# Attention kernel: products of the second kind of unit computed one slot later, with one more probability buffer

## The edit

The products of a unit of kind 1 are issued one slot later, directly ahead of those of kind 2, so that a turn has eight places with products instead of twelve: slots 0, 3, 6, 9 hold kind 0, slots 2, 5, 8, 11 hold kinds 1 and 2, slots 1, 4, 7, 10 hold none. Kind 1 of the odd quarters gets a buffer of its own (`probs[3]`, 2048 float32 per partition), and the exponentials of kind 1 wait for the products of six units ago instead of three.

```diff
-        probs = [sb(f"probs{n}", [128, w], F32) for n, w in enumerate((2048, 2048, 1024))]
+        probs = [sb(f"probs{n}", [128, w], F32) for n, w in enumerate((2048, 2048, 1024, 2048))]
...
+        def buffer(unit):
+            hq, kind = divmod(unit, 3)
+            return 3 if kind == 1 and hq % 2 == 1 else kind
...
                 wait(pe, masked, b * MASKS + (4 * hq + (1, 3, 4)[kind]))
                 if kind == 0 and hq % 2 == 0:
                     wait(pe, pv_copied, b * 2 + hq // 2)
-                v, p = v_ones[ring], probs[kind][:, :]
+                v, p = v_ones[ring], probs[buffer(unit)][:, :]
...
                     if m:
                         maxima(it - 1, rm, 4 * slot)
-                    if b:
+                    if b and slot % 3 == 0:
+                        products(it - 2, rb, slot)
+                    if b and slot % 3 == 2:
+                        products(it - 2, rb, slot - 1)
                         products(it - 2, rb, slot)
                     if m:
                         maxima(it - 1, rm, 4 * slot + 1)
...
                     wait(act, score_ready, b * CHUNKS + (chunk + 1))
                     if n == 0:
-                        wait(act, pv_done, b * UNITS + (unit - 2))
-                    act.activation(probs[kind][:, 512 * n:512 * n + 512], score_ps[:, (ring + chunk) % 3],
+                        wait(act, pv_done, b * UNITS + (unit - (5 if kind == 1 else 2)))
+                    act.activation(probs[buffer(unit)][:, 512 * n:512 * n + 512], score_ps[:, (ring + chunk) % 3],
                                    ACT.Exp, scale=SCALE).then_inc(exp_done, 1)
...
                 apart(pool, b)
-                tiles = probs[kind][:, :].rearrange("p (ra i) -> p ra i", i=16 if kind == 2 else 32)
+                tiles = probs[buffer(unit)][:, :].rearrange("p (ra i) -> p ra i", i=16 if kind == 2 else 32)
```

## What the kernel has to compute

```python
def attention(x, Wc_down, Wq_up, Wkv_up, Wc_proj):      # x is the layernorm of the input
    latent = x @ Wc_down
    q = (latent @ Wq_up).reshape(Bsz, Tlen, 16, 8)
    kv = latent @ Wkv_up
    k, v = kv[..., :8], kv[..., 8:]
    att = einsum('bthd,bsd->bhts', q, k) / sqrt(8)
    att = softmax(where(causal, att, -inf), axis=-1)
    return einsum('bhts,bsd->bthd', att, v).reshape(Bsz, Tlen, 128) @ Wc_proj

def linear(x, ternary_weight, bias, act_scale):         # x is the layernorm of x + attention
    x_dq = clip(round(x / scale), -127, 127) * scale
    return x_dq @ (ternary_weight - 1).T + bias
x = x + attention(layernorm(x), ...)
x = x + linear(layernorm(x), ...)
```

## Where the time went without the edit

| | before |
|---|---|
| time, median of 3 runs | 674.93 us |
| profiled execution: its own time | 669.65 us |
| profiled execution: span | 667.9 us |
| mean granted TensorE clock | 0.97 |
| TensorE busy | 592.6 us (89%) |
| VectorE busy | 493.4 us (74%) |
| ScalarE busy | 444.4 us (67%) |
| GpSimd busy | 467.4 us (70%) |
| products (L397), 2048 matmuls, busy | 178.5 us |
| maxima (L422), 1024 matmuls, busy | 241.8 us |

### Profiler output for the unedited kernel

One profiled execution on the slowest core, in us unless ns is written; L12 is line 12 of the kernel. 1 busy time (PEld: TensorE's weight loads), 2 busy tenths in 40 slices (PEclk: granted clock), 3 DMA queues, 4 the chain that ended last, 5 costly groups with the idle time before them and its releaser, 6 DMA issues.

```text
span 667.9 us, 13588 instructions
## 1 busy us (share of the span) xinstructions
PE 592.6 (89%) x4808; PEld 320.5 (48%) x4808; DVE 493.4 (74%) x1245; ACT 444.4 (67%) x894; POOL 467.4 (70%) x657
## 2 busy tenths in 40 slices
PE   1458989999899999999999999899999999999960
PEld 0224445555455555555555555455555555554330
DVE  3157767888888888887888888687888887878123
ACT  2202677776778686777768687577768687767741
POOL 7511675869777786868697887668697876758652
PEclk9995999999999999999999999899999999999995
DMA  6323040412213141404132221304132221300100
GB/s 157 84 74 111 3 131 5 116 36 81 69 44 93 34 118 24 129 19 122 30 97 56 64 83 39 102 19 125 28 102 51 66 60 37 93 18 19 34 17 16
DMA packets 83892, 43.48 MB, mean 65 GB/s; under 512 B 30672, under 2 KB 83728, under 8 KB 83728
## 3 DMA queue, kind: packets, MB, share of 16 engines
q1 hardware_dynamic: 82752, 42.34, 24.4%
q10 hardware_dynamic: 1072, 0.27, 0.2%
HBM read 8.66 MB, written 4.19 MB: 19 GB/s over the span
## 4 chain that ended last, share of the span: by engine, by line
PE 42%; SPq 14%; POOL 14%; ACT 12%; issue 7%; DMA 5%; DVE 5%; POOLq 0%; ACTq 0%; DVEq 0%
PE pv_ps L397 14%; PE max_ps L422 11%; ACT probs L533 8%; SPq L285 7%; POOL probs L825 6%; PE score_ps L375 5%; DMA q_rows<-m_parts 4%; SPq L313 4%; DVE neg_max L636 2%; PE score_ps L378 2%; PE aux_ps L468 2%; PE aux_ps L457 2%; ACT xqT L602 1%; POOL kf L866 1%; PE score_ps L382 1%
## 5 line engine op out<-in xcount | busy, mean ns | idle before, releaser
L636 DVE TENSOR_REDUCE neg_max<-max_ps 128x1 f32<-128x352 f32 (+15 forms) x768 | 377.4, 525 | 115.0 <-PE max_ps L422 111.5
L533 ACT ACTIVATE probs<-score_ps 128x512 f32<-128x512 f32 x640 | 346.0, 604 | 120.3 <-PE score_ps L375 102.4
L825 POOL TENSOR_SCALAR_AFFINE_SELECT probs<-probs 128x512 f32<-128x512 f32 x256 | 278.1, 1102 | 132.4 <-ACT probs L533 132.3
L422 PE MATMUL max_ps<-k_max,q_rows 104*128 104x32 bf16 (+15 forms) x1024 | 241.8, 302 | 12.6 <-DMA q_rows<-q 6.6
L397 PE MATMUL pv_ps<-probs,v_ones 128*32 128x512 f32 (+3 forms) x2048 | 178.5, 443 | 11.5 <-ACT y_raw L559 5.2
L422 PEld LDWEIGHTS max_ps<-k_max,q_rows 104*128 104x128 bf16 x1024 | 121.8, 148 | 129.6 <-DVE neg_max L636 76.3
L375 PE MATMUL score_ps<-q_rows,k_rows 107*128 107x512 bf16 x256 | 88.0, 386 | 7.7 <-DMA q_rows<-m_parts 7.6
L397 PEld LDWEIGHTS pv_ps<-probs,v_ones 128*32 128x32 f32 x2048 | 47.9, 109 | 77.8 <-issue 59.1
L378 PE MATMUL score_ps<-q_rows,k_rows 107*128 107x384 bf16 x256 | 78.3, 331 | 2.3 <-ACT probs L533 2.2
L379 PE MATMUL score_ps<-q_rows,k_rows 107*128 107x128 bf16 x256 | 56.0, 219 | 0.0
L382 PE MATMUL score_ps<-q_rows,k_rows 107*128 107x256 bf16 x256 | 40.8, 273 | 0.5 <-ACT probs L533 0.2
(11 more groups left out here) (86 smaller groups left out, 550.0 us busy)
## 6 DMA issues: line engine op xcount, KB each, us to landing
q_rows<-q SPq DMA_DIRECT2D x144, 128.0 KB
xa<-in_L_attn_x_dram SPq DMA_DIRECT2D x16, 256.0 KB, 4.8
xr<-in_L_attn_x_dram SPq DMA_DIRECT2D x64, 64.0 KB, 2.4
out_dram<-o_sb SPq DMA_DIRECT2D x64, 64.0 KB, 2.1
k_max<-kf SPq DMA_DIRECT2D x16, 144.0 KB
k_max<-kf SPq DMA_DIRECT2D x16, 108.0 KB
q_rows<-one_hot SPq DMA_DIRECT2D x3, 512.0 KB, 6.7
q_rows<-m_parts SPq DMA_DIRECT2D x96, 8.0 KB, 2.8
```

Of the source, the lines that this page charges most:

```text
L422: s = pe.matmul(max_ps[:, k % 3, n * width:n * width + width], half[:, i:8 * T:NTILE], k_max[ring][0:K_MAX, n64, PAIR * second:PAIR * seco ...
L533: act.activation(probs[kind][:, 512 * n:512 * n + 512], score_ps[:, (ring + chunk) % 3], ACT.Exp, scale=SCALE).then_inc(exp_done, 1)
L636: dve.tensor_reduce(neg_max[:, p, tiles[0]:tiles[0] + n], src, AX_X, ALU.max, negate=True).then_inc(max_done, 1)
L825: pool.affine_select(out=v, in_=v, compare_op=ALU.is_ge, fill=0.0, base=0, pattern=[[0, 4], [1, TQ], [TQ, 8]], channel_multiplier=-1).then ...
```

## Expected

The prediction took TensorE's instruction order to bound the steady part. Savings of 10 to 16 us for places, plus 3 for masks, less 4 for VectorE and ScalarE, gave about 12 us off: 663 us, range 652 to 675 us.

## Measured

The edit cost 2.6% of the run time.

The changed kernel takes 687.4 us (median of 4 runs, 685.72 to 691.07) against 673.06 us for the kernel before, measured beside it. The ratio is 1.0265, with a 95% interval of 1.0224 to 1.0307: slower by 2.65%.

A forecast was written before the change was run, and what follows sets the result against it.

The forecast's parts named there:

- 0.15 to 0.25 us a place, 10 to 16 us in all: TensorE's price for each switch to four 32-column groups and back, beyond its work; 64 places removed over 16 batches.
- The 0.1 us added for going in: Estimated extra cost on TensorE between the end of a maximum's streaming and the products, raising 0.15 to 0.25 us a place.
- where TensorE sets the pace: Claim that nearly all of the 10 to 16 us saved falls in stretches bounded by TensorE's instruction order.
- The move evens the slots out: Kind 1's products leave slots 1, 4, 7 and 10, which all carry auxiliary matmuls; no separate size given.
- I count 3 us: Gain from TensorE's 14.4 us wait for masks ahead of products, as kind 1 has a slot more for its masks.
- I take back 4 us: Loss because VectorE gets no new maxima and ScalarE no new scores during a merged block of 1.4 us.
- The strongest way to the other side: 64 merged blocks drain the maxima queue, TensorE waits 0.4 us each: 10 us slower, about 685 us; slower by over 1%: 0.15.
- a busy share of 89%: TensorE's busy share of the span in the kernel before, given with the claim that its instruction order bounds the steady part.

## Afterwards

### Why the prediction failed

The kernel was forecast at 663 us, 12 us faster. It measured 687.4 us beside 673.06 us for the kernel before: 1.0265, slower.

**The main cause** is a wait that the moved products had covered. TensorE, ScalarE and GpSimd each work through a fixed order. In slot 7 ScalarE does two exponentials, then a layernorm that waits for a value from GpSimd, then two more exponentials. The products of unit 7 were TensorE's work while ScalarE was held there. The change moved them one slot on, so TensorE ran into the wait, and then did the products after it instead of during it. TensorE's wait for exponentials ahead of kind 1's scores rose from 2.2 to 18.5 us over the span. With ScalarE's layernorm behind its exponentials the changed kernel took 677.54 us, 1.0051 of the kernel before instead of 1.0265: half of the loss went by the profiled spans, four fifths by the ratios; the same edit on the kernel before gave 0.9979 (0.9929 to 1.0029). With only unit 7's products back in slot 7 it took 681.0 us, 1.0098.

**"0.15 to 0.25 us a place, 10 to 16 us in all": real, but smaller.** In the chain of waits the places of kind 1 and kind 2 took 1.00 and 0.57 us as long as they stood separately, and 1.43 us merged: 0.14 us a place, 9 us for 64. In five turns at a granted clock of 1.00 in both kernels TensorE's busy part fell from 35.55 to 35.17 us a turn, 0.1 us a place, 6 us over 16 turns. The 0.1 us added for going in showed in neither. And the forecast took the saving as time off the turn, "where TensorE sets the pace": in the same turns TensorE's idle part rose from 0.75 to 2.71 us, so a turn went from 36.30 to 37.88 us. Over all turns the loss is smaller, 14 to 16 us, because some turns are as long in both kernels, one of them 39.2 us.

**"The move evens the slots out": this is the step that failed.** The forecast put the move of kind 1's products out of slots 1, 4, 7 and 10 at no cost, even at a small gain. It counted how much work each slot holds for TensorE, and didn't ask what the other engines were doing while TensorE did it. The move cost 1.15 us of new idle time a turn ahead of kind 1's scores in slot 8, 0.52 us in slot 1, where the projection waits for VectorE's `y_t`, and 0.21 us in slot 10, with next to nothing at these places before. The first went in two runs, with ScalarE's layernorm last and with unit 7's products back. That the other two are of the same kind, results of another engine that the products had covered, is read from the trace; no run took them away.

**GpSimd comes onto the chain.** The scores of unit 4 now come behind TensorE's wait in slot 1 and around the merged block of slot 2. GpSimd's masks of unit 4 therefore begin at 15.5 us after the batch's first exponential instead of 14.5 (15.0 with the block behind all four chunks of scores), and from there GpSimd works 14.3 us without waiting for another engine, up to the very layernorm value that ScalarE needs in slot 7. Its share of the chain that ended last rose from 14% to 27%, and TensorE's fell from 42% to 32%. So the wait that TensorE ran into was also later than before. How much of the loss is the lost cover and how much the later value was not separated: with unit 7's products back the value is as late as in the changed kernel (15.4 us), and TensorE's wait there is gone all the same.

**"I count 3 us" for masks: the wait went, but didn't show in the time.** The 14.4 us that the forecast started from are idle time of the weight loads; they fell to 4.7 us. The matmuls themselves had waited 5.1 us for masks, and now wait 0.9.

**"I take back 4 us" for VectorE and ScalarE: wrong size and wrong place.** VectorE's idle time for maxima rose from 111.5 to 126.7 us, but TensorE's wait for VectorE fell, that of the weight loads from 76.3 to 69.1 us and that of the matmuls from 4.7 to 3.4. A run with maxima inside two of the four blocks took 691.87 us, 1.0286. The strongest way to the other side that the forecast named, VectorE drained by the blocks and then making TensorE wait while it catches up, came to 685 us. The time was about right by luck: the reason was another, and 64 times 0.4 us is 26 us, which gives 10 us only if the saving is taken off it, not if it comes on top.

**ScalarE behind the merged block** looks like the cause in the waits: its idle time for kind 1's scores rose from 17.2 to 64.4 us. With the layernorm behind the exponentials it stayed at 63.5 us, and half of the loss or more was gone. With the block behind all four chunks that wait was 11.3 us, and the kernel still took 689.01 us, 1.0231, with other waits in its place. With the third chunk ahead of the block it was 59.4 us, at 683.69 us and 1.0148. The place of the block within its slot was worth 1.2% at most in these runs; it isn't the main cause.

**What stays open.** With the layernorm edit the changed kernel is still 0.5% above the kernel before by the ratio, though it saves 6 to 9 us of TensorE's work. Five turns of it in a row at a granted clock of 1.00 (209.8 to 396.8 us) took 37.40 us each, against 37.88 in the changed kernel and 36.30 in the kernel before. The waits of the matmuls left in its trace, for masks (9.6 us, 5.1 before), for the copy to `y_raw` (10.2 us, 5.2 before) and for `y_t` (6.7 us), are large enough to account for it, but they were only read, not tested one by one. Nor did a run start GpSimd's string on time and leave all else as it is.

The Trainium skill, "Perfetto Trace Analysis", section "Identifying the Most-Contended Engine", says that the busy share of matmuls is a bad measure of how close a kernel is to its limit. No run here measures how close this kernel is to its limit. What the runs show is that a busy share of 89%, which the prediction took as its sign that TensorE's order sets the time, didn't make saved work saved time: the busy part of a turn fell by 0.4 us and the turn grew by 1.6. The same page of the Trainium skill, section "Optimization Strategy", advises to find the gaps on the engine in question and what blocks it there; here that comparison, between the two traces, led to the 1.22 us gap in slot 8.

### What to carry to other kernels

In a software pipeline whose engines each have a fixed order, a piece of work is also the cover for whatever another engine is waiting for at that moment. Before moving it, list what the neighbours do during it: if the next instruction depends on an engine that is itself held by a third one, the wait that was hidden can come out, as 1.15 us a turn did here. Then follow the late result back to where it began; here it was a string of 14.3 us on GpSimd that the same change had made to start 1 us later. And when a wait in the list looks large after a change, check whose idle time it is: with the 64 us of ScalarE's idle time left in place the kernel came back to 0.5% above the kernel before, once TensorE's 18.5 us were gone. Compare busy time only between stretches of the same granted clock: ten turns seemed to save 0.61 us each, five turns at 1.00 throughout 0.38, and a part of the difference is a single stretch of 3.4 us at 0.51.

### What the runs showed of the hardware

Going from full-width matmuls to four column groups of 32 and back costs 0.10 to 0.14 us of TensorE's time for each place, at a granted clock of 1.00 (0.38 us of busy time a turn for four places; 1.43 us merged against 1.00 + 0.57 us apart). The merged block isn't one uniform stream: where the second half's mask is late it stops in the middle, as in the run with the layernorm last, where the second half began at 316.57 us after a wait of 0.59 us.

The granted clock of the kernel before fell to 0.51 for 3.4 us (430.1 to 433.5 us of its trace) right after TensorE had waited 2.99 us for a transfer. The changed kernel idles more, 2.71 us a turn at a clock of 1.00, and has no such stretch in its ten steady turns.
